# A four-layer graph network on one core: where the degree look-up, the norms and the destination gathers stand in the woven plan

## What was changed

- `same` is woven between the places of `look`, and the node places are dealt out anew: 14 evenly over `deg`, 2.2 to each place of `look`, the rest by weight over the later stages.
- GpSimd's power with exponent -0.5 in `columns` is replaced by ScalarE's square root, VectorE's reciprocal and one Newton step.
- A new stage `fetch`, strewn through `s0a`, gathers the destination rows and stores them; `d0a` loads them as contiguous blocks.
- The message is scaled by VectorE for four tiles at once and no longer by four instructions of ScalarE; its products on TensorE are a step of their own, and in every row stage the transposes now stand ahead of the products.
- The rectification of the node blocks goes from ScalarE to VectorE.

```diff
--- before
+++ after
@@ RowStage.vector, RowStage.scalar
         def send(b):
-            self.multiplied.wait(dve, b + 1)
+            self.messaged.wait(dve, b + 1)
             if b >= e.DY:
                 self.msg_stored.wait(dve, b - e.DY)
-            nc.vector.tensor_tensor(self.msg(b), tiles(e.p_m[0:self.rows, :]), over_tiles(self.message_bias, self.rows),
-                                    ALU.add).then_inc(self.msg_ready.sem, 1)
+            if self.message_bias is not None:
+                by, op = over_tiles(self.message_bias, self.rows), ALU.add
+            else:
+                by, op = self.message_scale[0:self.rows, b * TPB:(b + 1) * TPB].unsqueeze(2).to_broadcast([self.rows, TPB, P]), ALU.mult
+            nc.vector.tensor_tensor(self.msg(b), tiles(e.p_m[0:self.rows, :]), by, op).then_inc(self.msg_ready.sem, 1)
...
         def send(b):
-            self.multiplied.wait(act, b + 1)
+            self.messaged.wait(act, b + 1)
             if b >= e.DY:
                 self.msg_stored.wait(act, b - e.DY)
-            if self.message_scale is None:
-                last = nc.scalar.activation(flat(self.msg(b)), e.p_m[0:self.rows, :], ACT.Copy)
-            else:
-                for t in range(TPB):
-                    i = b * TPB + t
-                    last = nc.scalar.activation(self.msg(b)[:, t], e.p_m[0:self.rows, t * P:(t + 1) * P], ACT.Copy,
-                                                scale=self.message_scale[0:self.rows, i:i + 1])
-            last.then_inc(self.msg_ready.sem, 1)
+            nc.scalar.activation(flat(self.msg(b)), e.p_m[0:self.rows, :], ACT.Copy).then_inc(self.msg_ready.sem, 1)
 
         steps = []
         if self.turns:
@@ RowStage.tensor
             if b >= 1:
-                if self.updates:
-                    self.y_ready.wait(pe, b)
-                if self.message is not None:
-                    self.msg_ready.wait(pe, b)
+                self.y_ready.wait(pe, b)
             if self.sums is not None:
                 self.window_loaded.wait(pe, b)
             if self.bias is not None:
                 nc.tensor.matmul(e.p_y[0:self.rows, :], c.unit_rows[:, 0:self.rows], self.bias, start=True, stop=False)
             for t in range(TPB):
-                if self.updates:
-                    to = e.p_y[0:self.rows, t * P:(t + 1) * P]
-                    if self.sums is not None:
-                        last = nc.tensor.matmul(to, c.same[:, b * TPB + t], e.window[:, b % e.DW, t], start=self.bias is None,
-                                                stop=self.bias is None)
-                    if self.update is not None:
-                        last = nc.tensor.matmul(to, self.hT(b)[:, self.cols(t)], self.update, start=False, stop=t == TPB - 1)
-                if self.message is not None:
-                    last = nc.tensor.matmul(e.p_m[0:self.rows, t * P:(t + 1) * P], self.hT(b)[:, self.cols(t)], self.message,
-                                            start=True, stop=True)
+                to = e.p_y[0:self.rows, t * P:(t + 1) * P]
+                if self.sums is not None:
+                    last = nc.tensor.matmul(to, c.same[:, b * TPB + t], e.window[:, b % e.DW, t], start=self.bias is None,
+                                            stop=self.bias is None)
+                if self.update is not None:
+                    last = nc.tensor.matmul(to, self.hT(b)[:, self.cols(t)], self.update, start=False, stop=t == TPB - 1)
             last.then_inc(self.multiplied.sem, 1)
+
+        def compose(b):
+            self.hT_ready.wait(pe, b + 1)
+            if b >= 1:
+                self.msg_ready.wait(pe, b)
+            for t in range(TPB):
+                last = nc.tensor.matmul(e.p_m[0:self.rows, t * P:(t + 1) * P], self.hT(b)[:, self.cols(t)], self.message,
+                                        start=True, stop=True)
+            last.then_inc(self.messaged.sem, 1)
...
             steps.append((self.mult_lag + 4, sum_up))
-        steps.append((self.mult_lag, multiply))
         if self.turns:
             steps.append((self.turn_lag, turn))
+        if self.updates:
+            steps.append((self.mult_lag, multiply))
+        if self.message is not None:
+            steps.append((self.mult_lag, compose))
@@ FirstNodes
+        def rectify(b):
+            dve.wait_ge(self.a_done, b + 1)
+            if b >= self.DH:
+                dve.wait_ge(self.y_done, b - self.DH + 1)
+            nc.vector.tensor_scalar(self.aT[:, b % self.DH], self.p_a[:, :], c.b1_col[:, 0:1], 0.0, ALU.add, ALU.max).then_inc(self.aT_ready, 1)
+
+        return [(11, finish), (9, rectify), (2, statistics), (11, statistics2), (2, parts), (11, parts2), (2, spreads), (11, spreads2),
                 (2, variance), (11, variance2), (3, inverse), (12, inverse2), (3, shifts), (12, shifts2)]
 
     def scalar(self, act):
         nc, c = self.nc, self.c
-
-        def rectify(b):
-            act.wait_ge(self.a_done, b + 1)
-            if b >= self.DH:
-                act.wait_ge(self.y_done, b - self.DH + 1)
-            nc.scalar.activation(self.aT[:, b % self.DH], self.p_a[:, :], ACT.Relu, bias=c.b1_col[:, :]).then_inc(self.aT_ready, 1)
 
         def lift(b):
             act.wait_ge(self.turned, b + 1)
@@ -877,7 +881,7 @@
                 self.normed_stored.wait(act, b - self.D2)
             self.ln2.apply(act, self.h2[:, b % self.D2], self.y[:, b % self.DY], b).then_inc(self.normed, 1)
 
-        return [(9, rectify), (7, lift), (5, apply), (14, apply2), (2, deviation), (11, deviation2)]
+        return [(7, lift), (5, apply), (14, apply2), (2, deviation), (11, deviation2)]
@@ new stages, Columns
+class Fetch(Stage):
+
+
+    D = 3
+
+    def __init__(self, w, c, count, table, out, x):
+        self.c, self.nc, self.count, self.table, self.out, self.x = c, w.nc, count, table, out, x
+        self.brought, self.kept = w.landing("fetch_brought", self.D, TPB), w.landing("fetch_kept", self.D)
+        self.last_lag = 1
+
+    def finished(self, eng):
+        self.kept.wait_all(eng, self.count)
+
+    def gpsimd(self, pool):
+        def bring(b):
+            if b >= self.D:
+                self.kept.wait(pool, b - self.D)
+            for t in range(TPB):
+                i = b * TPB + t
+                self.nc.gpsimd.indirect_dma_start(
+                    out=self.x[0:SIDE, b % self.D, t], out_offset=None, in_=self.table,
+                    in_offset=bass.IndirectOffsetOnAxis(ap=self.c.side_row[0:SIDE, i:i + 1], axis=0),
+                    bounds_check=self.table.shape[0] - 1, oob_is_err=False).then_inc(self.brought.of(b), 16)
+        return [(0, bring)]
+
+    def sync(self, sp):
+        def keep(b):
+            self.brought.wait(sp, b)
+            sp.dma_start(slot_rows(self.out, b, SIDE), self.x[0:SIDE, b % self.D]).then_inc(self.kept.of(b), 16)
+        return [(1, keep)]
+
+
+class AllOf:
+
+
+    def __init__(self, *stages):
+        self.stages = stages
+
+    def finished(self, eng):
+        for stage in self.stages:
+            stage.finished(eng)
+
+
 class Columns(Stage):
 
 
     def __init__(self, w, c, look, scratch, regs):
         self.w, self.c, self.nc, self.count, self.look, self.regs = w, c, w.nc, 1, look, regs
         T = c.tiles
-        self.least, self.least_dst, self.some, self.power, self.gate = (scratch(T) for _ in range(5))
+        self.least, self.least_dst, self.some, self.root, self.power, self.gate = (scratch(T) for _ in range(6))
         self.real, self.skip = scratch(c.side_tiles), scratch(c.side_tiles)
-        self.link, self.powered, self.scaled, self.sided, self.chosen = (
-            w.sem(f"col_{n}") for n in ("link", "powered", "scaled", "sided", "chosen"))
-
-    def gpsimd(self, pool):
-        def run(b):
-            pool.wait_ge(self.link, 2)
-            self.nc.gpsimd.tensor_tensor(self.power[:, :], self.least[:, :], self.c.minus_half[:, 0:1].to_broadcast([P, self.c.tiles]),
-                                         ALU.pow).then_inc(self.powered, 1)
-        return [(0, run)]
+        self.link, self.rooted, self.powered, self.scaled, self.sided, self.chosen = (
+            w.sem(f"col_{n}") for n in ("link", "rooted", "powered", "scaled", "sided", "chosen"))
 
     def vector(self, dve):
         nc, c = self.nc, self.c
@@ -1346,8 +1386,16 @@
             dve.wait_ge(self.sided, 2)
             nc.vector.tensor_tensor(c.write_at[0:SIDE, :], self.skip[0:SIDE, :], side[:, :], ALU.add)
             nc.vector.scalar_tensor_tensor(c.rep[0:SIDE, :], side[:, :], float(c.nodes), c.rep[0:SIDE, :], ALU.is_lt, ALU.mult).then_inc(self.sided, 1)
+            dve.wait_ge(self.rooted, 1)
+            nc.vector.reciprocal(self.power[:, :], self.root[:, :]).then_inc(self.powered, 1)
             dve.wait_ge(self.powered, 1)
-            nc.vector.tensor_tensor(self.some[:, :], self.power[:, :], self.gate[:, :], ALU.mult).then_inc(self.sided, 1)
```

(84 more changed lines are left out.)

## The computation

```python
def _edge_norm(edge_index, n_nodes, dtype):
    src, dst = (edge_index[0], edge_index[1])
    w = (src != dst).astype(dtype)
    deg = jax.ops.segment_sum(w, src, num_segments=n_nodes)
    dis = jnp.where(deg > 0, jax.lax.rsqrt(jnp.maximum(deg, 1.0)), 0.0)
    return (src, dst, dis[src] * dis[dst] * w)

def _cheb_conv(x, src, dst, norm, W0, W1, b):
    msg = norm[:, None] * x[src]
    Tx1 = -jax.ops.segment_sum(msg, dst, num_segments=x.shape[0])
    return x @ W0 + Tx1 @ W1 + b

h = jax.nn.relu(_cheb_conv(x, src, dst, norm, W1_0, W1_1, b1))
return jax.nn.relu(_cheb_conv(h, src, dst, norm, W2_0, W2_1, b2))
...
h = jnp.maximum(_layernorm(x, axis=-1), 0.0)
x = x + _L0_gnn_ref(h, edge_index, ...)   # Chebyshev, above
x = x + _L1_gnn_ref(...)                  # messages, GRU, layer norm
x = x + _L2_gnn_ref(...)                  # FiLM per relation
x = x + _L3_gnn_ref(...)                  # neighbour sum and self product
```

## Baseline

| | |
|---|---|
| median of three runs | 3143.4 us (3137.67 to 3148.03) |
| the profiled execution | 3149.93 us, span 3148.2 us |
| busy: TensorE (PE), VectorE (DVE), ScalarE (ACT), GpSimd (POOL) | 2409.2, 2099.0, 1863.1, 1247.5 us |
| first look-up gather issued; norm column done | 183.15 us; 467.5 us |
| node blocks added up by VectorE (L821) from 184 to 443 us | 42 |
| GpSimd's first gather of destination rows in `d0a` | near 631 us |
| ScalarE's first step of the second phase | 1121.87 us |

### One profiled run, no edit

How to read it: one execution, slowest core, us unless ns; L and a number is a source line. 1 busy time by engine, 2 the same in 40 slices (tenths; PEclk the granted TensorE clock), 3 DMA queues, 4 the chain that set the end, 5 groups by cost and what they waited for, 6 DMA issues and landing times. The chain is left out here.

```text
span 3148.2 us, 52159 instructions
## 1 busy us (share of the span) xinstructions
PE 2409.2 (77%) x14940; PEld 1935.2 (61%) x14940; DVE 2099.0 (67%) x8317; ACT 1863.1 (59%) x4725; POOL 1247.5 (40%) x1194
## 2 busy tenths in 40 slices
PE   4578517777679968899999994788989887866573
PEld 0156406666668836666777662687878786755463
DVE  7757516566336638998888996677777775755351
ACT  0169608877567647665555663556665655667551
POOL 5767770076570068521111223643333000065066
PEclk9889759989899979999999997799999998978887
DMA  2456516578799945554444443333433325933382
GB/s 69 116 168 187 172 49 191 176 209 254 217 267 252 291 138 173 162 170 133 138 141 131 139 150 127 86 113 111 121 110 111 98 88 145 288 111 115 108 216 81
DMA packets 613113, 481.81 MB, mean 153 GB/s; under 512 B 50794, under 2 KB 501605, under 8 KB 612820
## 3 DMA queue, kind: packets, MB, share of 16 engines
q1 hardware_dynamic: 580052, 446.87, 48.0%
q0 software_dynamic: 32768, 31.53, 4.3%
HBM read 285.17 MB, written 213.95 MB: 159 GB/s over the span
## 5 line engine op out<-in xcount | busy, mean ns | idle before, releaser
L246 ACT ACTIVATE c_n_hn<-c_n_x,c_n_ln_shift,c_n_ln_rstd 128x128 f32<-128x128 f32 x784 | 322.8, 482 | 261.4 <-issue 253.2
L234 POOL TENSOR_TENSOR b_g_ln_rstd<-b_g_ln_var,minus_half 128x4 f32<-128x4 f32 x126 | 154.7, 1228 | 490.7 <-DVE b_g_ln_var L218 490.7
L434 POOL DMA_INDIRECT c_arena<-d_x,at_src x100 | 99.6, 996 | 379.3 <-DMA c_arena<-s_x 351.5
L2037 PE MATMUL c_n_t<-ident,c_n_hn 128*128 128x128 f32 x784 | 135.3, 301 | 147.7 <-ACT c_n_hT L2017 104.8
L1834 DVE SCALAR_TENSOR_TENSOR c_arena<-c_arena 128x512 f32<-128x512 int32 x200 | 125.0, 687 | 140.2 <-ACT c_arena L1867 140.1
L1709 PE MATMUL b_p_y<-b_center,b_g_eT 128*128 128x128 f32 x1008 | 199.2, 280 | 6.7 <-DVE b_g_eT L1547 6.7
L2037 PEld LDWEIGHTS c_n_t<-ident,c_n_hn 128*128 128x128 f32 x784 | 97.4, 154 | 167.1 <-issue 157.0
L1650 ACT ACTIVATE b_g_zn<-b_p_y,b_g_ln_rstd 128x128 f32<-128x128 f32 x504 | 144.1, 372 | 94.2 <-POOL b_g_ln_rstd L234 94.0
L1710 PE MATMUL b_p_y<-b_center,b_g_nT 128*128 128x128 f32 x1008 | 196.1, 277 | 0.0
L434 POOL DMA_INDIRECT b_e_x<-d_x,at_src x100 | 112.0, 1120 | 206.4 <-DMA b_e_x<-s_x 179.2
L434 POOL DMA_INDIRECT a_e_x<-in_x,a_side_row x112 | 109.5, 978 | 198.5 <-DMA msg<-a_e_msg 164.6
(11 more groups left out here) (276 smaller groups left out, 7703.4 us busy)
## 6 DMA issues: line engine op xcount, KB each, us to landing
n_x<-a_n_y SPq DMA_DIRECT2D x98, 256.0 KB
n_h<-a_n_h SPq DMA_DIRECT2D x98, 256.0 KB, 3.5
b_g_h<-n_h SPq DMA_DIRECT2D x98, 256.0 KB, 3.0
b_g_x<-n_x SPq DMA_DIRECT2D x98, 256.0 KB, 3.6
n_x<-b_g_y SPq DMA_DIRECT2D x98, 256.0 KB, 2.0
c_n_x<-n_x SPq DMA_DIRECT2D x98, 256.0 KB, 3.0
a_n_x<-in_x SPq DMA_DIRECT2D x97, 256.0 KB, 3.7
out<-c_n_y SPq DMA_DIRECT2D x97, 256.0 KB, 3.2
```

What stands on the lines that cost most here:

```text
L234: self.nc.gpsimd.tensor_tensor(self.part(self.m.rstd, b)[:, 0], self.part(self.m.var, b)[:, 0], minus_half[0:self.rows, :], ALU.pow).then_ ...
L246: last = self.nc.scalar.activation(out[:, t], x[:, t], ACT.Relu, bias=self.column(self.m.shift, b, t), scale=self.column(self.m.rstd, b, t))
L434: nc.gpsimd.indirect_dma_start(out=self.x(b)[:, t], out_offset=None, in_=table, in_offset=bass.IndirectOffsetOnAxis(ap=column(b * TPB + t) ...
L2037: last = nc.tensor.transpose(self.p_t[:, t * P:(t + 1) * P], self.hn[k][:, b % self.DN, t], c.ident[:, :])
```

## Timing with the edit

Run time went down by 2.3%.

The changed kernel takes 3071.06 us (median of four runs, 3069.19 to 3074.4) against 3145.1 us for the one before in the same comparison: ratio 0.9769, interval 0.975 to 0.9789, so 74 us faster. The profiled execution has a span of 3069.9 us (3148.2 before), with a granted clock of 0.914 (0.901).

The account below looks back on a forecast made before the run. The prediction took the first phase to be held by the degree look-up, then by edge stages close to TensorE's limit and paced by gathers. Its terms, 14 + 35 + 25 = 74 us, gave 3069 us, range 3035 to 3105 us.

Parts of the forecast that it names:

- The look-up, forecast 14 us: First phase, degree look-up: replacing GpSimd's power by root and Newton takes about 14 us off the path; gathers stay as long.
- 69 against 50 to 55: First phase: node blocks predicted ahead of the look-up's end, 69 after the change instead of 50 to 55, fitting only just.
- Fourteen blocks fewer in the edge stages, forecast 35 us: Edge stages after the look-up: about 14 node blocks leave, each costing TensorE 3.9 us; up to 55 us, say 35.
- Gathers off the destination stage and TensorE's wait behind messages, forecast 25 us: First-phase edge stages: 112 gathers run under the source stage, which loses TensorE's 39.5 us message wait; only 25 us for both.
- Phases two and three, forecast nothing: Phases two and three: only the order of transpose and product on TensorE changes, worth about nothing.
- The forecast way to a slower kernel: First phase: look-up stretched to 330 us or more, source stage paced by its own gathers; 3155 us; slower had 0.03.

## Looking back

### Why the total was right and three of its terms were not

The prediction of 3069 us met the measured 3071 us, but not term by term, and that its errors cancelled is luck. The 74 us have several causes of similar size and no single main one. Two kernels between the one before and the changed one take them apart. The new plan alone, with its 14 node blocks moved into the look-up, brought 19.5 us. A kernel that has beside it the removed power, the new order on TensorE and the rectification on VectorE, but gathers and message as before, took 34 us less than that (3127 to 3093 us). The two traces, whose executions are 39 us apart, show where: 11 us at the norm column, 18 us in the first convolution's source stage, 12 us in the third phase, and 2 us lost elsewhere. The fetch stage, which moves the destination gathers, and the new message, which VectorE scales for four tiles at once and whose products are a step of their own, together brought the last 20 to 22 us. Each comparison is uncertain by some 6 us (0.2%).

**The look-up, forecast 14 us: right, a little oversized.** The power on GpSimd is gone, and from the last gathered degree to the finished norm column it is 4.0 us and no longer 17.8 us. The last gather landed 3.6 us later than before, so the column is 10 us earlier. In the seven kernels that have the change it is done between 453.5 and 462.6 us, against 467.5 us before, so the 10 us are uncertain by some 5; no run took the power back alone. The forecast that the look-up itself stays as long, and that 14 more blocks fit into it, held; it counts 69 against 50 to 55, and VectorE had started 58 against 44 by then. They fit with far more room than said: VectorE, ScalarE and TensorE still stand still for some 45 us at its end. VectorE waited 43.2 us there in the kernel before and 35.4 us with the new plan alone, 14 blocks more; with these blocks taken back out of the changed kernel it waited 99.8 us. So the room came mostly from moving the comparisons between the gathers, a step to which the prediction gave no price.

**Fourteen blocks fewer in the edge stages, forecast 35 us: half of it.** Put on the old kernel alone, the new plan gave 19.5 us; with the blocks taken back out of the look-up, the changed kernel lost 16 us. The step that failed took the destination stage of the first convolution to be close to TensorE's limit because TensorE was busy 123 of 160 us. That stage took 175 us with 16 blocks and 173 us with 12: its 112 gathers set the time, and the blocks ran in the gaps. The prediction itself says that the gathers pace this stage, and still credits the blocks there. TensorE's busy share told how full the stage was, not what ended it. In the changed kernel, where that stage has no gathers, four blocks cost 11 us.

**Gathers off the destination stage and TensorE's wait behind messages, forecast 25 us: the size is near, the mechanism was not.** The first convolution's two stages went from 334 to 290 us together; 12 us of that came with the plan alone, and 32 us stand against the 25. The gains are not a sum. With the gathers alone put back the kernel took 3073 us, with ScalarE's scaling alone put back 3068 us, and with both put back, and the message's products joined to the update's step again, 3093 us. Moving the gathers under the source stage shortened the destination stage from 174 to 144 us and lengthened the source stage from 117 to 146 us, because SyncE stores each fetched block in the queue in which the source stage's loads stand, and waited 119.6 us there for gathers; VectorE then waited 25.4 us for those loads, and not at all without the fetch stage. So the 143 us of gathers stay on the path, in another stage. What is gained is that they now run over a stage that had its own work to do. With the gathers in the destination stage, the new message instead shortens the source stage itself, 117 us against 130 us. Each hides the other. Whether the wide scaling or the separate step of the products does it, no run tells apart.

The larger part of TensorE's wait behind ScalarE's messages went without the fetch stage and without the new message. In the source stage it was 42.4 us with the new plan alone, 16.6 us with the new order and the moved rectification beside it, the message still scaled by ScalarE, and gone with the new message; the stage took 148, 130 and 117 us. That the order did the first of these steps fits its effect in the third phase, but no run shows it: the order was put back alone only where the gathers paced the source stage, and the rectification only beside the new message.

**Phases two and three, forecast nothing: the second right, the third 14 us off.** With products ahead of transposes again, and nothing else changed, the third phase of the trace went from 1186 to 1200 us, the length it had before. The median of that kernel rose by 7.5 us only, within the uncertainty, so the 14 us rest on the traces: three with the old order have a third phase of 1200 to 1201 us, six with the new one 1185 to 1188 us. The difference lies in its source stage, 176 to 177 us from the first to the last message product with the old order and 160 us with the new. There TensorE had waited 46 us for ScalarE to take the previous message out of PSUM, with ready transposes behind that product. With the transposes first, they run while ScalarE empties that message: TensorE still waits 39.7 us, but for the copy ahead of it, and the 17 us over 25 blocks are 0.7 us for each, near the 0.58 us of one such copy. The prediction called the order "about nothing" without looking at what TensorE waits for in that stage. This gain, and the 7 us more in the first convolution's stages, made up for the 16 to 20 us too many in the node blocks and the 4 us too many in the look-up.

The Trainium skill, "PSUM — Partial Sum Buffer", section "Engine vs sequencer instructions", says that matmuls start and complete in program order. The trace agrees: the wait sat at the product's line with 46.0 us before and 45.9 us with the old order back, and moved to the transpose's line, at 39.7 us, with the new one.

The forecast way to a slower kernel, a look-up stretched to 330 us by the added work, did not happen: VectorE was busy 220 of 277 us there.

### What to carry to other kernels

Before crediting a moved transfer, look at which queue will wait for it and what stands behind it there: GpSimd's gathers left one stage and paced the next through SyncE's stores. A high busy share does not say that a stage is bound by that engine; change its work and see whether its length moves, or look for a steady issue with no gaps, as the gathers' 1.3 us. Two gains that each vanish when taken back alone can be real as a pair: the gathers' place and the new message were worth 20 to 22 us together. On an engine that works in program order, put the instruction whose input is ready ahead of the one that waits for a buffer to be emptied; here that took one stage from 177 to 160 us.

### What the runs showed of the hardware that was not expected

The square root on ScalarE, the reciprocal (0.77 us) and the three short Newton steps on VectorE (0.26 us each) put the norm column 4.0 us behind the last gather; GpSimd's power alone, over the same 128x100 elements, took 16.5 us. The Trainium skill, "GPSIMD Engine Reference", section "8. Key points", has VectorE about twice as fast for elementwise work. Here the whole chain that replaces the power, ScalarE's root in it, is about four times as fast as that one instruction.

GpSimd issued the gathers of 112 rows at the same pace in both places: 978 ns and 0.3 us to the next issue in the destination stage before, where the DMA share was 0.79, and the same 978 ns under the source stage, where it was 0.87.
